# Expert results scatter-added onto a copy of x, and a last stage in the same block as the experts

**Profile.** How to read it: one execution, slowest core, us unless ns; L and a number is a source line. 1 busy time by engine, 2 the same in 40 slices (tenths; PEclk the granted TensorE clock), 3 DMA queues, 4 the chain that set the end, 5 groups by cost and what they waited for, 6 DMA issues and landing times. The chain is left out here.

```text
span 3223.4 us, 61672 instructions
## 1 busy us (share of the span) xinstructions
PE 2984.4 (93%) x18320; PEld 2566.9 (80%) x18321; DVE 2333.2 (72%) x3059; ACT 1111.6 (34%) x1914; POOL 792.3 (25%) x827
## 2 busy tenths in 40 slices
PE   4789999993999999999999999999999999999889
PEld 2367768662998988888988889898989898889845
DVE  3324543526898989899898998989898989954234
ACT  1212231313343434344344343434343434433200
POOL 0007100000323232322332323232323232321144
PEclk8899999996999999999999999999999999999989
DMA  6522323215687968978889796979787987862199
GB/s 242 203 85 80 117 74 115 91 59 189 177 241 197 247 181 235 244 201 239 216 221 247 197 239 178 265 179 243 205 239 179 240 248 198 234 191 85 33 318 320
DMA packets 305246, 619.96 MB, mean 192 GB/s; under 512 B 27540, under 2 KB 175508, under 8 KB 269240
## 3 DMA queue, kind: packets, MB, share of 16 engines
q0 software_dynamic: 63088, 260.20, 35.6%
q1 hardware_dynamic: 229064, 334.16, 30.9%
q10 hardware_dynamic: 13056, 25.17, 2.0%
HBM read 364.54 MB, written 254.89 MB: 192 GB/s over the span
## 5 line engine op out<-in xcount | busy, mean ns | idle before, releaser
L1078 PE MATMUL ph<-x_hi,w_hi 128*128 128x256 f32 x3944 | 1125.8, 285 | 11.0 <-DVE w_lo L1237 5.4
L1078 PE MATMUL ph<-x_lo,w_hi 128*128 128x256 f32 x3944 | 1118.2, 284 | 0.0
L1078 PE MATMUL ph<-x_hi,w_lo 128*128 128x256 f32 x3944 | 1118.0, 283 | 0.0
L1078 PEld LDWEIGHTS ph<-x_hi,w_hi 128*128 128x128 f32 x3944 | 758.3, 192 | 33.0 <-issue 8.4
L1078 PEld LDWEIGHTS ph<-x_lo,w_hi 128*128 128x128 f32 x3944 | 758.4, 192 | 10.3
L1078 PEld LDWEIGHTS ph<-x_hi,w_lo 128*128 128x128 f32 x3944 | 758.0, 192 | 0.0
L1281 DVE TENSOR_TENSOR_SCAN h_states<-dA,h_states 128x1024 f32<-128x1024 f32 x256 | 585.5, 2287 | 8.3
L1092 PE MATMUL po<-w_hi,h_hi 128*128 128x512 f32 x980 | 393.6, 402 | 79.2 <-DVE h_lo L1263 79.1
L1144 ACT ACTIVATE h_hi<-hidden 128x256 fp32r<-128x256 f32 x490 | 203.4, 415 | 716.5 <-DVE hidden L1258 711.4
L1092 PE MATMUL po<-w_lo,h_hi 128*128 128x512 f32 x980 | 388.0, 396 | 0.0
L1092 PE MATMUL po<-w_hi,h_lo 128*128 128x512 f32 x980 | 384.3, 392 | 0.0
(11 more groups left out here) (193 smaller groups left out, 3686.8 us busy)
## 6 DMA issues: line engine op xcount, KB each, us to landing
bc<-bc_d SPq DMA_DIRECT2D x130, 1024.0 KB, 6.6
ud_d<-h_states POOLq DMA_DIRECT2D x128, 1024.0 KB, 10.3
w_raw<-in_w SPq DMA_DIRECT2D x336, 256.0 KB, 7.6
ys_d<-og POOLq DMA_DIRECT2D x70, 512.0 KB, 6.4
xin<-in_x SPq DMA_DIRECT2D x8, 1024.0 KB, 9.3
xn_d<-xno ACTq DMA_DIRECT2D x8, 1024.0 KB, 9.9
xnT_d<-xnT ACTq DMA_DIRECT2D x8, 1024.0 KB, 8.4
xn_b<-xnT_d SPq DMA_DIRECT2D x4, 2048.0 KB, 9.2
```

Source lines behind the costliest of these rows:

```text
L1078: last = eng.matmul(ph[RING4[f]][:, n * SLOTS:(n + 1) * SLOTS], w[f][:, at:at + P], x[:, c, :], start=(n == 0 and c == 0 and p == 0), stop ...
```

**Timings so far.**

- time, median of 3: 3225.59 us (3221.18 to 3225.8)
- profiled execution: 3224.85 us, span 3223.4 us
- TensorE busy: 2984.4 us, 93% of the span
- VectorE busy: 2333.2 us, 72%
- ScalarE / GpSimd busy: 1111.6 us / 792.3 us
- 800 to 2900 us (steps with scan): TensorE about 96% busy, VectorE 87 to 90%, transfers 0.82 to 0.84
- 3080 to 3223 us (last stage): TensorE 138.4 of 143 us, transfers 1.00, 334 GB/s
- DMA: 619.96 MB, mean 192 GB/s

**Computes.**

```python
x = L0_attn_x                      # 4 x 1024 x 512, float32
xn = layernorm(x)
# Mamba branch: conv, selective scan (512 channels, 16 states), gate
y = scan(...) + u * D
attn = (y * silu(r)) @ W_out + xs
# expert branch: 8 experts, 2 per token, 512 -> 1792 -> 512
probs = softmax(xn @ gate_w); w, idx = top_k(probs, 2); w /= sum(w)
h = silu(x_sorted @ w1[e]) * (x_sorted @ w3[e])
ffn = sum_k w[:, k] * (h @ w2[e])[k]
return x + attn + ffn
```

**Modification.** Expert results no longer go to `ys` by slot. ScalarE scales each row by the weight of its slot while it copies it from PSUM, and GpSimd scatter-adds 128 rows at a time to `acc`, a copy of x made in memory during the second stage; unused slots carry token numbers beyond the last token, whose rows in `xn` and `acc` are zeroed. The weights are scattered by slot like the token numbers. The accumulation of the two halves and of the two experts of a token is all done by these transfers. In a step with scan the second scatter-add is issued between the gather and the add of y, and the result buffer is freed after that add. The last stage stands in the same block as the experts: W_out is loaded and split during the late expert steps, y W_out takes three passes, xs is turned by transposes into a PSUM bank of its own, and `acc` is loaded instead of x and the two result rows. Indentation is left out of the diff.

```diff
@@ routing, GpSimd (second stage)
             eng.dma_start(t.ids[:, :], d["ids"]...).then_inc(t.ids_loaded, 16)
+            for k in range(TOP):
+                for i in range(TT):
+                    eng.indirect_dma_start(out=d["wslot"], out_offset=bass.IndirectOffsetOnAxis(ap=t.place[:, k, i:i + 1], axis=0),
+                                           in_=t.wgt[:, k, i:i + 1], in_offset=None).then_inc(w_written, 16)
+            eng.dma_start(t.wslot[:, :], d["wslot"]...).then_inc(t.ids_loaded, 16)
+            for i in range(0, TT, 4):
+                eng.dma_start(d["acc"][i * P:(i + 4) * P, :], d["x"][i * P:(i + 4) * P, :]).then_inc(x_copied, 16)
@@ expert steps, SyncE
+    def rows_done():
+        eng.wait_ge(scan_step, ROWS * GROUP * NS + NS)
+        eng.wait_ge(dA_ready, ROWS * GROUP * 4)
+        eng.dma_start(t.wo[:, :, :], d["W_out"].rearrange("(c p) n -> p c n", p=P)).then_inc(t.wo_in, 16)
@@ expert steps, GpSimd
     def outputs(k):
         tile = meta(eng, 4, k, NT - 1)
-        half = meta(eng, 3, k, 1)
-        eng.wait_ge(out_copied, k * SH + 2 * SH)
-        eng.sem_inc(pool_sync, 1)
-        out = d["ys"][ds(tile, 1), :, :].rearrange("o (s p) n -> (o p) s n", p=P)
-        with eng.If(half > 0):
-            eng.dma_start(out, og[:, :, :], accum_op=ALU.add).then_inc(ys_out, 16)
-        with eng.Else():
-            eng.dma_start(out, og[:, :, :]).then_inc(ys_out, 16)
+        eng.tensor_copy(ido[:, :], t.ids[:, ds(tile * SH, SH)]).then_inc(ids_out, 1)
+        eng.wait_ge(ids_out, k + 1)
+        add_output(k, 0)
+    def add_output(k, s):
+        eng.wait_ge(out_copied, k * SH + SH + s + 1)
+        eng.sem_inc(pool_sync, 1)
+        eng.indirect_dma_start(out=d["acc"], out_offset=bass.IndirectOffsetOnAxis(ap=ido[:, s:s + 1], axis=0),
+                               in_=og[:, s, :], in_offset=None, compute_op=ALU.add).then_inc(added_out[s], 16)
+    def second_output(k):
+        eng.wait_ge(added_out[0], k * 16 + 16)
+        add_output(k, 1)
     def stored(k):
-        eng.wait_ge(ys_out, k * 16 + 16)
+        eng.wait_ge(added_out[1], k * 16 + 16)
         eng.sem_inc(og_free, 1)
     def body(k, scan):
         ...
         gather(k + 2)
         with eng.If(k > 0):
-            stored(k - 1)
+            second_output(k - 1)
         add_y(row, k, 0)
         added(k, 0)
+        with eng.If(k > 0):
+            stored(k - 1)
         eng.wait_ge(y_final, k + 1)
@@ expert steps, ScalarE
+        tile = meta(eng, 4, k, NT - 1)
         for s in range(SH):
-            eng.activation(og[:, s, :], po[s][:, :], ACT.Copy).then_inc(out_copied, 1)
+            eng.activation(og[:, s, :], po[s][:, :], ACT.Copy,
+                           scale=t.wslot[:, ds(tile * SH + s, 1)]).then_inc(out_copied, 1)
@@ last stage, TensorE
-            for c in range(CC):
-                eng.matmul(pz[i][:, :], yg[i][:, c, :], wo[:, c, :], start=(c == 0), stop=False, skip_group_check=True)
-            for c in range(CC):
-                last = eng.matmul(pz[i][:, c * P:(c + 1) * P], xs[i][:, c, :], t.ident[:, :], start=False,
-                                  stop=(c == CC - 1), skip_group_check=True)
+        for c in range(CC):
+            eng.transpose(pt[i][:, c * P:(c + 1) * P], xs[i][:, c, :], t.ident[:, :])
+        eng.wait_ge(yl_ready, tile + 1)
+        for c in range(CC):
+            for p, (y, w) in enumerate(((yhi, t.wo_hi), (yhi, t.wo_lo), (ylo, t.wo_hi))):
+                last = eng.matmul(pz[i][:, :], y[k % HB][:, c, :], w[:, c, :], start=(c == 0 and p == 0),
+                                  stop=(c == CC - 1 and p == 2))
@@ last stage, GpSimd and VectorE
-                    for k, buf in enumerate((e1, e2)):
-                        eng.indirect_dma_start(out=buf[i][:, :], out_offset=None, in_=d["ys"].rearrange("t s n -> (t s) n"),
-                                               in_offset=bass.IndirectOffsetOnAxis(ap=sl[i][:, k:k + 1], axis=0)).then_inc(e_in[i], 16)
+        eng.dma_start(acc[k][:, :], d["acc"][ds((b * TPB + k) * P, P), :]).then_inc(acc_in[k], 16)
...
+        eng.tensor_tensor(ylo[k % HB][:, :, :], yg[k % NB][:, :, :], yhi[k % HB][:, :, :].bitcast(F32),
+                          ALU.subtract).then_inc(yl_ready, 1)
+        eng.tensor_tensor(acc[k][:, :], acc[k][:, :], pz[i][:, :], ALU.add).then_inc(sum_step, 1)
+        eng.wait_ge(sum_step, tile + 1)
+        eng.tensor_tensor(acc[k][:, :], acc[k][:, :], pt[i][:, :], ALU.add).then_inc(summed, 1)
```

More of the change, by code:

```diff
@@ L395, in mamba_front @@
         slots_ready = sem("slots_ready")
+        w_written = sem("w_written")
+        x_copied = sem("x_copied")
         block = ctx.enter_context(nc.Block())
@@ new lines, in experts_and_scan @@
+    sb = lambda n, s, dt=F32: ctx.enter_context(nc.sbuf_tensor(n, s, dt))
+    sem = lambda n: ctx.enter_context(nc.semaphore(n))
+    ps = lambda n: early.enter_context(nc.psum_tensor(n, [P, HALF], F32))
+    esb = lambda n, s: early.enter_context(nc.sbuf_tensor(n, s, F32))
+    raw = [sb(f"w_raw{f}", [P, CHUNK]) for f in range(WR)]
+    whi = [sb(f"w_hi{f}", [P, CHUNK], F32R) for f in range(NF)]
+    wlo = [sb(f"w_lo{f}", [P, CHUNK], F32R) for f in range(NF)]
+    y_piece = sb("y_piece", [P, 2, PIECE])
@@ new lines, in experts_and_scan @@
+    sr_piece = sb("sr_now", [P, 2, PIECE])
+    xg = sb("xg", [P, SH, DM])
+    xhi = sb("x_hi", [P, DC, SLOTS], F32R)
+    xlo = sb("x_lo", [P, DC, SLOTS], F32R)
+    hid = [sb(f"hidden{i}", [P, SLOTS]) for i in range(3)]
+    hhi = [sb(f"h_hi{i}", [P, SLOTS], F32R) for i in range(HR)]
+    hlo = [sb(f"h_lo{i}", [P, SLOTS], F32R) for i in range(HR)]
+    og = sb("og", [P, SH, DM])
+    idc = sb("ids_now", [P, SH], U32)
+    warm = sb("table_warm", [P, 1])
+    ido = sb("ids_out", [P, SH], U32)
@@ new lines, in experts_and_scan @@
+    with ExitStack() as later:
+        t.wo = later.enter_context(nc.sbuf_tensor("W_out", [P, CC, DM], F32))
+        t.wo_hi = later.enter_context(nc.sbuf_tensor("W_out_hi", [P, CC, DM], F32R))
+        t.wo_lo = later.enter_context(nc.sbuf_tensor("W_out_lo", [P, CC, DM], F32R))
+    delta = esb("delta_b", [P, 2, SEQ])
+    du = esb("du_b", [P, 2, SEQ])
+    bc = [esb(f"bc{i}", [P, 2, SEQ]) for i in range(2)]
+    dA = [esb(f"dA{i}", [P, 2, SEQ]) for i in range(2)]
+    hs = [esb(f"h_states{i}", [P, 2, SEQ]) for i in range(2)]
@@ new lines, in experts_and_scan @@
+    ph = [ps(f"ph{i}") for i in range(HR)]
+    po = [ps(f"po{i}") for i in range(SH)]
+    px = [ps(f"px{i}") for i in range(2)]
+    raw_in = [sem(f"raw_in{f}") for f in range(NF)]
+    whi_done = sem("whi_done")
+    w_ready = sem("w_ready")
+    xg_in = sem("xg_in")
+    xg_turned = sem("xg_turned")
+    xhi_ready = sem("xhi_ready")
+    xT_ready = sem("xT_ready")
+    up_done = sem("up_done")
+    tanh_done = sem("tanh_done")
+    gate_step = sem("gate_step")
+    val_done = sem("val_done")
@@ new lines, in experts_and_scan @@
+    hhi_done = sem("hhi_done")
+    hid_done = sem("hid_done")
+    down_done = sem("down_done")
+    out_copied = sem("out_copied")
+    added_out = [sem(f"outputs_added{i}") for i in range(SH)]
+    ids_out = sem("ids_out_ready")
+    ids_now = sem("ids_now_ready")
+    row_in = sem("row_in")
+    y_in = sem("y_in")
+    y_added = sem("y_added")
+    h_free = [sem(f"h_free{i}") for i in range(2)]
+    og_free = sem("og_free")
+    bc_in = [sem(f"bc_in{i}") for i in range(2)]
+    dA_ready = sem("dA_ready")
@@ new lines, in experts_and_scan, with before, meta @@
+    scan_step = sem("scan_step")
+    y_final = sem("y_final")
+    y_out = sem("y_out")
+    act_sync = sem("act_sync")
+    pool_sync = sem("pool_sync")
+    t.bc_in, t.y_final, t.y_out, t.scan_step = bc_in, y_final, y_out, scan_step
+    block = t.block
+    def before(f, ring):
+        same = [g for g in range(f) if ring[g] == ring[f]]
+        if same:
+            return same[-1] + NF
+        return max(g for g in range(NF) if ring[g] == ring[f])
+    def meta(eng, what, k, most):
+        return eng.value_load(t.meta[0:1, what, ds(k + 1, 1)], min_val=0, max_val=most)
@@ new lines, in all_steps @@
+    def all_steps(eng, body, rows_done=None, last_row=None):
+        with eng.Fori(0, BATCH) as b:
+            with eng.Fori(0, PAIRS) as r:
+                row = b * PAIRS + r
+                with eng.Fori(0, GROUP) as j:
+                    body(row * GROUP + j, (row, r, j))
+        if rows_done:
+            rows_done()
+        for first, count in ((0, LATE), (LATE, PLAIN - LATE)):
+            with eng.Fori(0, count) as j:
+                live = meta(eng, 2, ROWS * GROUP + first + j, 1)
+                with eng.If(live > 0):
+                    body(ROWS * GROUP + first + j, None)
+            if first == 0 and last_row:
+                last_row()
@@ new lines, in body @@
+                outputs(k)
+                second_output(k)
+                stored(k)
+                eng.wait_ge(xg_in, k * 32 + 96)
+                eng.sem_inc(pool_sync, 1)
```

(293 more changed lines are left out.)

783 lines of the change are left out of this document (230 added, 553 removed).

**Effect.** Change in run time: +3.4%.

The kernel after the change takes 3331.74 us (median, 3329.1 to 3337.32) against 3224.97 us before: ratio 1.0336, interval 1.0318 to 1.0354, 107 us slower. The forecast was 13 us slower.

A forecast was written before the change was run, and what follows sets the result against it. Expert steps were taken as held by TensorE with VectorE close behind, the last stage by TensorE and transfers both nearly full. 3225.6 - 41 (last stage) + 54 (expert steps) = 3238 us, range 3180 to 3310.

The forecast's parts named there:

- the loss of the expert steps: Expert steps: two GpSimd scatter-adds a step cost about 1 us a step, 60 us, taken as 54 us.
- The last stage gives 41 us: Last stage: tiles of 3.4 instead of 4.33 us save 29 us, half the gap before them 12 us.
- The front costs nothing: Front: the copy of x and weight scatters run on GpSimd and queues while TensorE is busy, costing nothing.
- The release of the state buffer comes 4 us later: Expert steps: second scatter-add holds GpSimd 2.54 us, its bytes ahead of y perhaps 2 us; release about 4 us later.
- 2.7 us of the delay are slack, 1 us a step is left: Expert steps: GpSimd's wait for the turned tile, 2.7 us a step, absorbs most of 4 us; about 1 us remains.
- The rival: Expert steps: slack takes up the scatter-adds whole, only the last stage's gain is left, 3185 us; faster given 0.40.

**Why the direction was right and the size wrong.**

Main cause, settled by the runs: in every step with scan but the first, GpSimd issued a scatter-add of 2.3 us in the mean (up to 3.5) between the gather and the add of y whose landing frees VectorE's state buffer. With only these two issues exchanged and everything else of the change kept, the kernel took 3213.1 us instead of 3331.7, and the kernel before 3222.5 beside it. The forecast was 13 us slower, the small rest of 54 us lost and 41 us gained, with a chance of 0.53 for slower; measured were 107 us. What failed is the loss of the expert steps, put at 54 us (1 us a step), measured at 137 us.

- *The last stage gives 41 us, by a shorter tile and half of the gap ahead of the first.* It gave 36.5 us. A tile of 128 tokens went from 4.33 to 3.3 us late in the stage, estimated at 3.4, but to 3.55 in the mean (4.41 before), which saved 27 us of the forecast 29. TensorE's gap between the last expert matmul and the last stage went from 25.2 to 17.3 us instead of about 13; it ended with the landing of the first load of xs.
- *The front costs nothing* (the copy of x and the weight scatters run beside a busy TensorE). It cost 11.8 us, and up to 16.1 in other kernels with the same front. About half arises in the first 45 us, where the zeroing transfers go out together beside the first weight loads, the rest between 400 and 500 us, while x is copied. This was read from the traces and not tried alone. TensorE being "busy" there did not mean that its feeders had slack.
- *The release of the state buffer comes 4 us later: 2.54 us of GpSimd, perhaps 2 us of transfer.* The mechanism was the forecast one, the term 1.5 us a step too small. The release came about 5.5 us later: from the start of the gather to the add 7.0 instead of 3.9 us, from the add to the release 11.0 instead of 8.6 us. The indirect transfers are longer beside VectorE: a scatter-add took 1.6 us in the late steps without scan, where VectorE is idle for most of the time, and 2.68 us in the mean of all; the gather 1.0 and 2.2 us. Sorted by the VectorE instruction that ran beside most of its first microsecond, a scatter-add of the kernel after took 1.61 us with VectorE idle (8 of them), 1.64 us beside a subtraction that reads the turned tile from PSUM (35), 3.0 to 3.5 us beside the scans, the last multiplication of a state buffer and the splitting of weights, whose inputs are all in SBUF (87), but 2.0 us beside the first multiplication of a state buffer (5), whose inputs are there as well. The Trainium skill (SBUF — State Buffer, "Who interferes with whom") says that a VectorE instruction with two SBUF inputs contends with a GpSimd instruction that reads SBUF. The trace agrees in the direction; the VectorE instructions with all inputs in SBUF are also the longer ones, and no run here separates the two.
- *2.7 us of the delay are slack, 1 us a step is left.* This step failed. The 2.7 us a step were GpSimd's wait for the turned tile, which stands ahead of the gather; the scatter-add that delays the buffer stands behind the gather. The wait did shrink, from 172.9 to 44.8 us, but that, with the wait for the other add of y (from 179.5 to 10.5 us), took up the first scatter-add of a step: the gather started 3.0 us behind the turned tile, 2.7 before. Nothing of it was left for the 5.5 us. VectorE, which had waited for a release 40 times, 26.3 us in all, waited 228.8 us, TensorE's wait for VectorE's results grew from 76.9 to 170.3 us, and a step grew by 2.2 us (32.35 to 34.53), the expert steps by 137 us. That 3.3 of the 5.5 us were borne all the same is no work of this slack, and that it lies near the 2.7 us forecast is luck; where this room lies is not shown. It doesn't give way evenly: with direct transfers in the same places the release came 2.4 us later and the expert steps grew by only 10 us. By the forecast's own subtraction 5.5 less 2.7 us would have been 179 us in 64 steps, so neither the delay nor the slack alone gives the measured loss. VectorE was 87 to 90% busy in this stretch before the change; that this left it too little time to catch up is argued and not shown.
- *Not in the forecast at all: the clock.* Of the 2.2 us by which a step grew, 0.7 us are more busy time of TensorE for the same matmuls. The granted clock's mean over the steps with scan fell from 1.00 to 0.97 to 0.98, and with the two issues exchanged it was 0.99 to 1.00 again. So 1.5 us of waiting in a step came with another 0.7 us at the lower clock.
- *The rival, that the scatter-adds are absorbed and only the last stage is left (3185 us),* is nearly what the expert steps do when the second one stands behind the add of y: they took 2285.8 us, 5.7 us above before. The time of 3213 us is still above 3185: in the profiled execution the front cost 15.9 us and the last stage gave 39.1 us. So the number of scatter-adds was not the trouble, nor their time alone.
- Two controls, both with expert results that go by slot to a scratch tensor and are missing from the output: with one direct transfer where the kernel before had it, and all the rest of the change, the kernel took 3200.8 us, so nothing else in it slows the expert steps. With direct transfers (0.57 to 0.93 us of GpSimd) in the scatter-adds' very places it took 3217.9 us; the place does harm only together with the length of the indirect instruction.
- A counter-example: moving the first scatter-add too, behind the wait for the other add of y, gave 3386.4 us, where 3205 to 3240 was expected. In its old place it filled a wait; behind it, it stood in front of the gather and the add, and the gather started 9.7 us behind the turned tile. Part of this loss is another wait, that of TensorE for the result buffer, which was not separated.

**What to carry to other kernels.**

Judge a new instruction on a helper engine by the chain that runs through its place, not by that engine's mean slack, and see whether the slack stands ahead of that place or behind it: here one exchange of two issues on an engine busy for 37% of the span was worth 119 us of 3332. Issue first what another engine waits for, then what nobody waits for, and put the latter into a wait that exists anyway. When TensorE's waits grow by a few per cent, look at its granted clock as well: a third of the expert steps' loss went with it.

**What the runs showed of the hardware.**

- An indirect scatter-add of 128 rows of 2 KB held GpSimd for 1.6 us with VectorE mostly idle and, by its place beside the scan, for 2.3 us in the mean (the second of a step) or 3.3 us (the first); with both moved the first took 3.9 us. The gather of as many rows took 1.0 us and, in the mean of the kernel after, 2.2 us; a direct transfer of the same size 0.57 us, or 0.93 us where it accumulates.
- The 1 MB add of y landed later behind 256 KB in the same queue: 8.6 us from issue to release with nothing of the expert results ahead, 10.4 us behind a direct transfer, 11.0 us behind a scatter-add.
- From 1800 to 1870 us the kernel after was granted 0.83 in two stretches of 10 us, 1810 to 1820 and 1830 to 1840; TensorE had stood still for 2.83 us until 1810.6 and for 1.93 us until 1830.5. The other stretches show 1.00, also those behind gaps of 1.5 us at 1863 and 1867 us. With the two issues exchanged all are at 1.00, with two gaps of 1.5 us at 1807 and 1810 us. Seven stretches make no rule, and the runs don't show which gaps bring the clock down.
